# A graph network's attention pass: one pipeline stage more, and another order of VectorE's work

## The diff under test

The attention pass gets a fifth stage, D: the sums over edges and the update of the accumulators go from C (step t-1) to D (t-2); the subtraction of the spread maximum (d1, d), the exponential w and the weighting of v (vals) go from B to C. O and its copies lb and Ob go from Z to A. VectorE's order, TensorE's and ScalarE's are set anew, the factor fb gets three buffers, the spread maximum Me a PSUM tensor of its own, and the gathers wait for other places in VectorE's order. The steps that fill and drain the pipeline follow. No arithmetic changes. In the steps' functions the calls follow the new lists.

```diff
-        self.peel = (self.blocks - 3) % 3
+        self.peel = (self.blocks - 4) % 3 + 1
...
-    fb = sb("fb", [W, 66])
+    fb = [sb(f"fb{u}", [W, 66]) for u in range(3)]
...
+    pM = pb("pM", [128, 512])
...
-    pMe = pS[:, 256:256 + 6 * T]
+    pMe = pM[:, 0:6 * T]
...
-                "V": ["B fhi", "B fm", "B flo", "B cr", "A kj", "A vj", "A prod", "A alpha", "B X", "B Mhi", "B Mm",
-                      "B Mlo", "B df", "Z cont", "Z last", "A flag", "Z O", "B d1", "B d", "C facc", "C acc",
-                      "A scan", "Z OT", "B vals"],
-                "P": ["B Fb", "B Mn", "A q", "C agg3", "C agg7", "A aT", "B Me", "Z e"],
-                "A": ["A tb", "B fb", "B fbw", "B w", "Z lb", "Z Ob"],
+                "V": ["A kj", "A vj", "B fhi", "B fm", "B flo", "B cr", "A prod", "A alpha", "C d1", "C d", "Z cont",
+                      "Z last", "A flag", "A O", "D facc", "D acc", "B X", "B Mhi", "B Mm", "B Mlo", "B df", "Z OT",
+                      "A scan", "C vals"],
+                "P": ["B Fb", "A q", "D agg7", "B Mn", "Z e", "A aT", "B Me"],
+                "A": ["A tb", "A lb", "A Ob", "C w", "B fb", "B fbw"],
...
-        lead = {"Z": 2, "A": 1, "B": 0, "C": -1}
+        FULL = "ZABCD" if att else "ZABC"
+        DRAIN = ("ABCD", "BCD", "CD", "D") if att else ("ABC", "BC", "C")
+        lead = {"Z": 2, "A": 1, "B": 0, "C": -1, "D": -2}
...
         def v_kj(e, s):
             u = s.slot
             ge16(e, s_g, T, s)
+            after(e, "V", "vals", s - 3)
...
         def v_scan(e, s):
             u = s.slot
             if opening(s):
                 after(e, "V", "flag", s)
-                after(e, "P", "aT", s)
+            after(e, "P", "aT", s)
...
         def v_X(e, s):
+            after(e, "P", "Mn", s)
...
         def v_d1(e, s):
             u = s.slot
-            after(e, "P", "Me", s)
...
         def a_lb(e, s):
             u = s.slot
+            after(e, "V", "O", s)
...
         def a_fb(e, s):
             after(e, "V", "df", s)
-            after(e, "P", "agg3", s - 1)
             return e.activation(
-                fb[:, 0:64].rearrange("p (h c) -> p h c", h=H),
+                fb[s.slot][:, 0:64].rearrange("p (h c) -> p h c", h=H),
...
         def a_w(e, s):
             u = s.slot
-            after(e, "V", "d", s)
...
+            if "D" in on:
+                after(e, "V", "vals", dt)
+                hold(e)
+                p_fac(e, dt)
+                for j in range(T - 1):
+                    p_agg(e, dt, j)
+                p_agg(e, dt, T - 1).then_inc(pP, 1)
...
         def load_ids(e, s, b=None):
...
-                after(e, "V", "flag", s - 3)
+                after(e, "V", "O", s - 3)
...
-        gates = {0: ("acc", 4), 2: ("vals", 3), 4: ("vj", 1), 6: ("Mlo", 2)}
+        gates = {0: ("scan", 2), 1: ("vals", 4), 3: ("kj", 1), 4: ("vj", 1), 5: ("prod", 1), 6: ("flag", 1),
+                 7: ("acc", 4)}
```

More of the change, by code:

```diff
@@ L909, in p_Mn @@
             if j == 0:
+                if opening(s):
+                    after(e, "A", "Ob", s)
+                    hold(e)
                 after(e, "V", "cr", s)
@@ L930, in p_fac @@
         def p_fac(e, s):
-            return e.matmul(pFac[0:AR, :], fb[:, 0:AR], e0[0:W, :], start=True, stop=True)
+            return e.matmul(pFac[0:AR, :], fb[s.slot][:, 0:AR], e0[0:W, :], start=True, stop=True)
         def a_tb(e, s):
@@ L948, in a_fb @@
             after(e, "V", "df", s)
-            after(e, "P", "agg3", s - 1)
             return e.activation(
-                fb[:, 0:64].rearrange("p (h c) -> p h c", h=H),
+                fb[s.slot][:, 0:64].rearrange("p (h c) -> p h c", h=H),
                 df[:, 0:H].unsqueeze(2).to_broadcast([W, H, C]), ACT.Exp, scale=scale)
         def a_fbw(e, s):
-            return e.activation(fb[:, 64:64 + H], df[:, 0:H], ACT.Exp, scale=scale)
+            return e.activation(fb[s.slot][:, 64:64 + H], df[:, 0:H], ACT.Exp, scale=scale)
         def a_w(e, s):
             u = s.slot
-            after(e, "V", "d", s)
             return e.activation(vals[u][:, :, 64:64 + H], dd[:, :, 0:H], ACT.Exp, scale=scale)
@@ L974, in vector_step @@
             pV = prog["V"]
-            zt, at, bt, ct = t + 2, t + 1, t, t - 1
+            zt, at, bt, ct, dt = t + 2, t + 1, t, t - 1, t - 2
             if not att:
@@ L986, in vector_step @@
                 return
+            if "A" in on:
+                v_kj(e, at).then_inc(pV, 1)
+                v_vj(e, at).then_inc(pV, 1)
+            else:
+                missing(e, "V", t, "kj", "vj")
             if "B" in on:
@@ L994, in vector_step @@
             if "A" in on:
-                v_kj(e, at).then_inc(pV, 1)
-                v_vj(e, at).then_inc(pV, 1)
                 v_prod(e, at).then_inc(pV, 1)
@@ L999, in vector_step @@
             else:
[L1000 to L1008, removed]
+                missing(e, "V", t, "prod", "alpha")
+            if "C" in on:
+                if "B" not in on:
+                    after(e, "P", "Me", ct)
+                v_d1(e, ct).then_inc(pV, 1)
+                v_d(e, ct).then_inc(pV, 1)
             else:
-                missing(e, "V", t, "X", "df")
+                missing(e, "V", t, "d1", "d")
             if "Z" in on:
@@ L1017, in vector_step @@
                 v_flag(e, at).then_inc(pV, 1)
+                v_O(e, at).then_inc(pV, 1)
             else:
[L1019 to L1035, removed]
+                missing(e, "V", t, "flag", "O")
+            if "D" in on:
+                if "A" not in on:
+                    after(e, "P", "agg7", dt)
+                if "C" not in on:
+                    after(e, "V", "acc", dt - 1)
+                v_facc(e, dt).then_inc(pV, 1)
+                v_acc(e, dt).then_inc(pV, 1)
             else:
                 missing(e, "V", t, "facc", "acc")
+            if "B" in on:
+                v_X(e, bt).then_inc(pV, 1)
+                v_Mhi(e, bt).then_inc(pV, 1)
+                v_Mm(e, bt).then_inc(pV, 1)
+                v_Mlo(e, bt).then_inc(pV, 1)
+                if "A" not in on:
+                    after(e, "A", "fbw", bt - 1)
+                v_df(e, bt).then_inc(pV, 1)
+            else:
+                missing(e, "V", t, "X", "df")
+            if "Z" in on:
+                v_OT(e, zt).then_inc(pV, 1)
+            else:
+                missing(e, "V", t, "OT", "OT")
             if "A" in on:
@@ L1041, in vector_step @@
                 missing(e, "V", t, "scan", "scan")
[L1042 to L1047, removed]
+            if "C" in on:
+                v_vals(e, ct).then_inc(pV, 1)
             else:
@@ L1052, in tensor_step @@
             pP = prog["P"]
-            zt, at, bt, ct = t + 2, t + 1, t, t - 1
+            zt, at, bt, dt = t + 2, t + 1, t, t - 2
             if not att:
@@ L1073, in tensor_step @@
                 p_Fb(e, bt).then_inc(pP, 1)
[L1074 to L1077, removed]
             else:
-                missing(e, "P", t, "Fb", "Mn")
+                missing(e, "P", t, "Fb", "Fb")
             if "A" in on:
@@ L1085, in tensor_step @@
                 missing(e, "P", t, "q", "q")
[L1086 to L1095, removed]
-            else:
-                missing(e, "P", t, "agg3", "agg7")
+            if "D" in on:
+                after(e, "V", "vals", dt)
+                hold(e)
+                p_fac(e, dt)
+                for j in range(T - 1):
+                    p_agg(e, dt, j)
+                p_agg(e, dt, T - 1).then_inc(pP, 1)
+            else:
+                missing(e, "P", t, "agg7", "agg7")
+            if "B" in on:
+                p_Mc(e, bt)
+                for j in range(T):
+                    p_Mn(e, bt, j)
+                p_Mn(e, bt, T).then_inc(pP, 1)
+            else:
+                missing(e, "P", t, "Mn", "Mn")
+            if "Z" in on:
+                p_e0(e, zt)
+                p_e1(e, zt).then_inc(pP, 1)
+            else:
+                missing(e, "P", t, "e", "e")
             if "A" in on:
@@ L1107, in tensor_step @@
                 missing(e, "P", t, "Me", "Me")
[L1108 to L1112, removed]
         def scalar_step(e, t, on):
             pA = prog["A"]
-            zt, at, bt = t + 2, t + 1, t
+            at, bt, ct = t + 1, t, t - 1
             if "A" in on:
                 a_tb(e, at).then_inc(pA, 1)
-            else:
-                missing(e, "A", t, "tb", "tb")
+                a_lb(e, at).then_inc(pA, 1)
+                a_Ob(e, at).then_inc(pA, 1)
+            else:
+                missing(e, "A", t, "tb", "Ob")
+            if "C" in on:
+                if "A" not in on:
+                    after(e, "V", "d", ct)
+                a_w(e, ct).then_inc(pA, 1)
+            else:
+                missing(e, "A", t, "w", "w")
             if "B" in on:
@@ L1125, in scalar_step @@
                 missing(e, "A", t, "fb", "fbw")
[L1126 to L1136, removed]
         def scalar_mean(e, begin):
@@ L1163, in val_end @@
```

(26 more changed lines are left out.)

## The program it belongs to

```python
def _transformer_conv(x, src, dst, eattr, ..., H, C, concat):
    q = (x @ Wq + bq).reshape(n, H, C)
    k = (x @ Wk + bk).reshape(n, H, C)
    v = (x @ Wv + bv).reshape(n, H, C)
    e = (eattr @ We).reshape(-1, H, C)
    kj = k[src] + e
    alpha = jnp.sum(q[dst] * kj, axis=-1) / jnp.sqrt(jnp.float32(C))
    m = jax.ops.segment_max(alpha, dst, num_segments=n)
    a = jnp.exp(alpha - m[dst])
    s = jax.ops.segment_sum(a, dst, num_segments=n)
    a = a / (s[dst] + 1e-16)
    vj = v[src] + e
    out = jax.ops.segment_sum(a[..., None] * vj, dst, num_segments=n)
    ...
    return out + x @ Ws + bs

x = x + mean_layer(relu(layernorm(x)), edge_attr_16)
h = relu(layernorm(x))
h = prelu(_transformer_conv(h, ..., H=2, C=32, concat=True))     # pass 0
h = prelu(_transformer_conv(h, ..., H=2, C=32, concat=True))     # pass 1
h = _transformer_conv(h, ..., H=1, C=64, concat=False)           # pass 2
return x + h
```

## The kernel as it stood

| | before |
|---|---|
| time, median of 3 runs (lowest to highest) | 9022.52 us (9012.43 to 9027.55) |
| the profiled execution: its own time, its span | 9029.4 us, 9027.7 us |
| busy share of the span: TensorE, VectorE, ScalarE, GpSimd | 49%, 49%, 11%, 55% |
| busy in the stretch 4000 to 6000 us (attention): TensorE, VectorE, GpSimd | 926.05, 985.14, 1170.99 us |
| TensorE's granted clock, 0 to 300 us; 4000 to 6000 us | 0.94; 0.50 |
| DMA share in the stretch 4000 to 6000 us | 0.28 |

### Its profile

The page is one execution under the profiler, slowest core; times in us unless marked ns, Lnnn a source line. Parts: engine busy times, 40 slices in busy tenths (PEclk is TensorE's granted clock), DMA queues, the critical chain, the costliest instruction groups (busy, mean ns, idle before and its releaser), DMA issues. The chain is left out here.

```text
span 9027.7 us, 150515 instructions
## 1 busy us (share of the span) xinstructions
PE 4447.5 (49%) x36670; PEld 3425.4 (38%) x36670; DVE 4465.4 (49%) x15728; ACT 974.2 (11%) x4096; POOL 4939.6 (55%) x5118
## 2 busy tenths in 40 slices
PE   7974444444444445444444444445444444444444
PEld 5753333333333334333333333334333333333333
DVE  6554445544444544455445444444444444444445
ACT  2220000000000011000000000001000000000000
POOL 2225555555555544555555555553555555555554
PEclk9975555555555555555555555555555555555555
DMA  4532222222222222222222222222222222222222
GB/s 131 159 104 70 72 69 70 73 71 69 71 71 69 70 65 75 69 71 72 71 70 72 70 72 69 71 70 71 70 70 70 72 70 72 69 71 71 70 72 61
DMA packets 687684, 675.81 MB, mean 75 GB/s; under 512 B 369234, under 2 KB 506388, under 8 KB 687636
## 3 DMA queue, kind: packets, MB, share of 16 engines
q0 software_dynamic: 161600, 320.52, 14.7%
q1 hardware_dynamic: 496944, 301.76, 12.8%
q10 hardware_dynamic: 29092, 52.97, 2.0%
HBM read 652.96 MB, written 21.67 MB: 75 GB/s over the span
## 5 line engine op out<-in xcount | busy, mean ns | idle before, releaser
L1333 POOL DMA_INDIRECT Gall<-KV,sdn x4848 | 4792.1, 988 | 3474.5 <-DVE OTs L717 1608.0
L901 PE MATMUL pS<-ident,Fs 16*128 16x16 f32 (+1 forms) x606 | 152.1, 251 | 3028.3 <-DVE Fs L767 2828.9
L901 PEld LDWEIGHTS pS<-ident,Fs 16*128 16x128 f32 (+1 forms) x606 | 107.4, 177 | 3445.0 <-issue 3445.0
L928 PE MATMUL pG<-O,vals 128*66 128x42 f32 (+1 forms) x10784 | 1300.2, 308 | 15.1 <-issue 14.4
L706 DVE SCALAR_TENSOR_TENSOR O<-sdn,bf,iof 128x336 f32<-128x336 int32 x808 | 456.5, 565 | 1619.5 <-remote 896.1
L928 PEld LDWEIGHTS pG<-O,vals 128*66 128x66 f32 (+1 forms) x10784 | 1207.6, 223 | 60.8 <-ACT vals L965 28.7
L812 DVE TENSOR_TENSOR d<-al,pS 128x16 f32<-128x16 f32 (+1 forms) x606 | 100.3, 166 | 1415.0 <-remote 1382.7
L864 PE MATMUL pE<-bd,ea 128*128 128x256 f32 x1212 | 739.7, 714 | 13.0 <-PEq L971 12.6
L914 PE MATMUL pY<-fw,Ob 128*42 128x6 bf16 (+1 forms) x4848 | 257.8, 176 | 863.1 <-DVE cr L790 528.6
L869 PE MATMUL pE<-bd,ea 128*128 128x256 f32 x1212 | 642.8, 634 | 0.0
L748 DVE TENSOR_TENSOR kj<-kj,pQ 128x512 f32<-128x512 f32 x606 | 416.6, 687 | 398.3 <-remote 316.2
(11 more groups left out here) (177 smaller groups left out, 6302.9 us busy)
## 6 DMA issues: line engine op xcount, KB each, us to landing
db<-D SPq DMA_DIRECT2D x606, 256.0 KB
ea<-in_ea SPq DMA_DIRECT2D x606, 128.0 KB
Gall<-KV,sdn POOLq DMA_INDIRECT x4848
db<-D ACTq DMA_DIRECT2D x202, 256.0 KB, 3.7
qw<-QT SPq DMA_DIRECT2D x1818, 5.2 KB
dr<-in_dr SPq DMA_DIRECT2D x1212, 4.0 KB
ea<-in_ea SPq DMA_DIRECT2D x202, 64.0 KB, 3.6
sdn<-in_sdn SPq DMA_DIRECT2D x606, 12.0 KB
```

Source lines behind the costliest of these rows:

```text
L928: return e.matmul(sums[u][0:AR, 0:W], vals[u][:, j, 0:AR], O[u][:, j, :], start=j == 0, stop=j == T - 1)
L1333: e.indirect_dma_start(G[u][:, j, :], None, kvtab, bass.IndirectOffsetOnAxis(ap=sdn[u][:, j:j + 1], axis=0)).then_inc(s_g[u], 16)
```

## Timing with the edit

Change in run time: +0.14%.

| | before | changed |
|---|---|---|
| time, median of 38 runs (lowest to highest) | 9024.49 us (8994.14 to 9048.99) | 9035.89 us (9017.83 to 9057.19) |
| ratio, 95% interval | | 1.0014, 1.0007 to 1.002 |
| span of the profiled execution | 9027.7 us | 9040.8 us |
| TensorE, VectorE, GpSimd busy, 4000 to 6000 us | 926.05, 985.14, 1170.99 us | 921.03, 992.00, 1135.28 us |

What follows compares the result with a forecast made beforehand. It took VectorE's order, waiting for TensorE's late results, as the bound; from 9024.49 us, hiding 1.7 us in each of 606 steps (1030 us), less some 35 us for added drain steps, gave about 8030 us, range 7400 to 8950.

Steps and rivals of the forecast that it cites:

- Where it is bound: Attention block steps: no engine is full; VectorE's order meeting TensorE's results bounds them, idle 3034 us before O and d.
- Results come 4 to 7 us late, in one part of a step, and the lateness remains: TensorE's sums and Me reach O and d 4 to 7 us after their records end; this late arrival was expected to remain.
- About 1.7 us a step is hidden, 1030 us in all: Attention steps: reordering hides about 1.7 us of waits, giving 11.9 us a step; over 606 steps, 1030 us.
- The floor is the gathers' 10.3 us a step: GpSimd: eight gathers of 0.988 us with 0.30 us between set a least step of 10.3 us.
- The strongest way to be slower, the lateness on the scan with TensorE's work in one loop ahead of it, 9300 us: Scan behind TensorE's work: 6.7 us lateness makes steps 14.1 us, about 9300 us in all; chance of slower 0.16.
- One more drain step in each pass, 35 us: Pipeline end of each attention pass: one added drain step, costing some 35 us in all.

## Afterwards

### Why the prediction was wrong

The main cause of the unchanged time: in both kernels a step of about 13.6 us is a loop through the gathers, and the new order left that loop as long as it was. While GpSimd runs its indirect DMAs, the signals of TensorE's finished work reach the other engines late; the last one that VectorE needs comes about 2.5 us after the eighth gather of a block has started; and the first gather of the next block waits for VectorE work behind that signal. Before, the late signal was that of Me (the spread maximum), which d (its subtraction) waits for; after, it is that of Mn (the collected maxima), which X (their reduction) waits for. Before, a step was eighth gather to d 2.51 us, d to next gather 2.00, first gather to eighth 9.14; after, eighth gather to X 2.65, X to next gather 2.24, first gather to eighth 8.76: 13.65 us both times. With the gathers left out, the changed kernel took 5018.63 us and the kernel before 5174.92 us: TensorE's and VectorE's work fits into that, and the new order is worth 156 us there. How much of the 4017 us between 9035.89 and 5018.63 is lateness no run separates, since GpSimd's own time goes with the gathers: eight starts 1.25 us apart, 10.0 us a step.

How late the last signal comes goes by the number of gathers in a row. Over the whole traces, VectorE's waits of over 0.5 us for TensorE that end behind a run of gathers end 11.45 us after its first gather where the run has eight (median of 471 waits, changed kernel), and 22.69 us after it where the run has sixteen (median of 260, the kernel with one gate left): 1.43 and 1.42 us a gather, while the gathers start 1.25 us apart.

The steps of the prediction:

- *Where it is bound* (VectorE's waits for TensorE's late results): right. With no gathers, VectorE's idle time ahead of O (the one-hot matrix, the first operation behind the sums) went from 1422.3 to 6.3 us, and the time with it.
- *Results come 4 to 7 us late, in one part of a step, and the lateness remains*: half right, and this is the step that failed. It was taken as a delay of fixed size, of which work in between can hide a part. It is not fixed: some signals come through between gathers, and the last ones of a step mostly only behind the run of gathers. With all gates but one taken away, so that the gathers ran mostly sixteen at a time, X waited up to 17.9 us and the kernel took 10089.73 us. Putting uses farther behind their sources therefore only changed which operation meets the wait: d's 1415.0 us went, X got 1616.0 us.
- *About 1.7 us a step is hidden, 1030 us in all*: none was. Without gathers the new order saved 0.26 us a step; with them 0.
- *The floor is the gathers' 10.3 us a step*: the sum is right (eight starts 1.25 us apart), but it was not reached: the pause of 3.5 to 4 us between the gathers of two blocks is a part of the loop, and it stayed. The prediction took the gates of the gathers as followers of VectorE's order and never asked what the gathers do to the signals.
- *The strongest way to be slower, the lateness on the scan with TensorE's work in one loop ahead of it, 9300 us*: it did not come about. With three copies put on ScalarE that wait for Mn, for the e products and for aT (the scan's input), the three started within 0.20 us, so by the records TensorE had long done that work; the scan of the changed kernel waited 47.1 us in all. The lateness landed on X.
- *One more drain step in each pass, 35 us*: the kernel did get slower, by 11 us in all, and no run separates what of that the drain steps cost.

Letting the first gather go behind X rather than behind the scan took the changed kernel to 8826.00 us, 0.9794 of the kernel before, which shows that the place of a gate bears on the time. The gain was a quarter of what the loop promised, because the same loop closed again through the next gate, the one behind the accumulation: 2.66 + 1.81 + 8.89 us.

That a matmul's record ends does not say that its signal is out. The Trainium skill ("Perfetto Trace Analysis", section Per-engine timelines) says that the end of a TensorE record is estimated from its size, and that the acknowledgement by PSUM and the spread of the signal come after it, outside the record. The trace agrees: 8.4 us lie between the end of Mn's record and the instant at which VectorE and ScalarE both see it, and 0.02 us between the end of Me's record and the update of its semaphore, when no gather runs.

What stays open is how the gathers hold TensorE's signals back. The bytes do not: with plain loads of as many rows from SyncE in the gathers' place the kernel took 4953.37 us. VectorE's own reading of the signal is not late: a copy on ScalarE that waits for Mn started at the same instant as X. Whether only the signal is late or the writing of the result as well is not shown, since the ends of matmul records are modelled. And TensorE is not alone: SyncE's issues of the loads of a block, which wait for nothing after the first, start 1.43 and 1.41 us apart under the gathers (at 5016.70, 5018.13 and 5019.54 us in one step of the changed kernel) and 0.52 to 0.55 us apart without them, so the gathers hold up SyncE at about the same 1.43 us a gather.

### What to carry to other kernels

When a wait ends late by the records of the engine that it names, look at what ends together with it on the other engines before moving work into it: here the waits of d and of X ended 2.5 and 2.65 us after the eighth gather's start. Then follow the circle once round (wait, what it releases, what that releases, back to the wait) and add it up; an order that does not change a piece of the circle does not change the time. Two quick tests tell a lateness from real work: leave the suspected disturber out, and let an idle engine wait for the same signal.

### What the runs showed of the hardware that was not expected

- Signals of TensorE's finished work came 3 to 8 us after the records' end, with up to 17.9 us of waiting in the longest runs, while GpSimd issued indirect DMAs 1.25 us apart, and at once (no wait of O or X in 6.78 us) where it issued few. The last of them came 1.42 to 1.43 us a gather after the first gather of a run, for runs of eight and of sixteen. VectorE's signal in the same stretch took 0.03 us to ScalarE.
- SyncE's issues of loads were held up in the same stretches: 1.41 and 1.43 us apart instead of 0.52 to 0.55.
- Without gathers TensorE was busy 909.63 of 1000 us (1000 to 2000 us) and its granted clock was 0.50 there all the same, 1.2 GHz.
